# Moving the pick's key and product to another bank of PSUM, and a graph's first scores to another place in the step

**Trace summary.** The page is one execution under the profiler, slowest core; times in us unless marked ns, Lnnn a source line. Parts: engine busy times, 40 slices in busy tenths (PEclk is TensorE's granted clock), DMA queues, the critical chain, the costliest instruction groups (busy, mean ns, idle before and its releaser), DMA issues. The chain is left out here.

```text
span 4185.9 us, 66845 instructions
## 1 busy us (share of the span) xinstructions
PE 3326.6 (79%) x18330; PEld 2621.2 (63%) x18436; DVE 3301.2 (79%) x10072; ACT 1915.2 (46%) x2544; POOL 2921.6 (70%) x3105
## 2 busy tenths in 40 slices
PE   3555568887888888888888878888888887888879
PEld 2444456666666666666666666666666666766667
DVE  5777788887888878878888878887788877878755
ACT  3222244544545435444454544545454544544345
POOL 5777777776777767777777776777677777777700
PEclk9676789999999989999999999999899999999989
DMA  7455666667666666667766675667756676666623
GB/s 260 154 156 167 167 212 206 205 201 210 197 203 208 200 198 210 201 200 202 222 203 207 202 209 191 210 204 198 211 190 206 202 198 194 202 197 193 167 91 108
DMA packets 330988, 812.47 MB, mean 194 GB/s; under 512 B 67555, under 2 KB 199398, under 8 KB 297830
## 3 DMA queue, kind: packets, MB, share of 16 engines
q0 software_dynamic: 147456, 402.85, 35.2%
q1 hardware_dynamic: 130694, 359.98, 24.3%
q10 hardware_dynamic: 52704, 48.00, 3.4%
HBM read 756.02 MB, written 54.53 MB: 194 GB/s over the span
## 5 line engine op out<-in xcount | busy, mean ns | idle before, releaser
L428 POOL DMA_INDIRECT rows<-table,picks x2688 | 2549.7, 949 | 906.4 <-issue 801.4
L913 PE MATMUL att_ps<-wh,prob_t 128*128 128x257 f32 (+1 forms) x4096 | 994.8, 386 | 0.0
L530 DVE TENSOR_TENSOR update_ps<-update_ps,rows 128x256 f32<-128x256 f32 x2816 | 964.9, 419 | 0.0
L984 PE MATMUL z_ps<-gather_h,one_hot 128*128 128x256 f32 x4096 | 939.7, 389 | 6.0 <-DVE one_hot L544 5.2
L984 PEld LDWEIGHTS z_ps<-gather_h,one_hot 128*128 128x128 f32 x4096 | 783.9, 194 | 158.3 <-issue 48.0
L913 PEld LDWEIGHTS att_ps<-wh,prob_t 128*128 128x128 f32 x4096 | 751.5, 193 | 89.7
L428 POOL DMA_INDIRECT rows<-first_table,picks x384 | 363.7, 947 | 145.0 <-issue 134.6
L880 PE MATMUL nbr_ps<-ident_b,nbr_sign 128*128 128x128 bf16 x2048 | 179.3, 238 | 345.5 <-ACT nbr_sign L755 320.4
L544 DVE TENSOR_TENSOR one_hot<-z_ps,source_key 128x2048 f32<-128x2048 f32 x128 | 293.3, 2291 | 150.0 <-PE z_ps L974 146.6
L837 ACT ACTIVATE h<-x,ln_shift,ln_scale 128x256 f32<-128x256 f32 x128 | 76.8, 600 | 731.3 <-DVE ln_shift L682 731.3
L803 ACT ACTIVATE prob_t<-pt_ps 128x512 f32<-128x512 f32 x512 | 303.7, 593 | 213.3 <-PE pt_ps L905 213.1
(11 more groups left out here) (102 smaller groups left out, 4223.6 us busy)
## 6 DMA issues: line engine op xcount, KB each, us to landing
adj_pick<-adj SPq DMA_DIRECT2D x128, 1024.0 KB
adj_att<-adj SPq DMA_DIRECT2D x128, 1024.0 KB
rows<-table,picks POOLq DMA_INDIRECT x2688
x_upd<-x SPq DMA_DIRECT2D x128, 128.0 KB
x_rows<-x ACTq DMA_DIRECT2D x128, 128.0 KB, 2.5
x_att<-x_rows SPq DMA_DIRECT2D x128, 128.0 KB
out<-result ACTq DMA_DIRECT2D x128, 128.0 KB
gather_h<-table SPq DMA_DIRECT2D x7, 2048.0 KB, 18.9
```

The lines of the kernel that those rows point to most:

```text
L428: pool.indirect_dma_start(out=rows[:, slot, i * CH:(i + 1) * CH], out_offset=None, in_=first_table if "f" in stages else table, in_offset= ...
L530: written[i % 2] = done(dve.tensor_tensor(half, half, place, ALU.max))
L913: last = pe.matmul(att_ps[:, 0:CH + 1], prob_t[:, q, j, :], wh[:, bass.ds(place, 1), :], start=node_tile == 0, stop=node_tile == TILES_PER ...
L984: last = pe.matmul(row_ps, one_hot[:, node_tile, :], gather_h[:, node_tile, :], start=node_tile == 0, stop=node_tile == TILES_PER_GRAPH - 1)
```

**Timings so far.**

| what | value |
| --- | --- |
| time, median of 3 (lowest, highest) | 4187.94 us (4181.63, 4190.42) |
| profiled execution: time, span | 4187.69 us, 4185.9 us |
| TensorE matmul busy | 3326.6 us (79%) |
| VectorE busy | 3301.2 us (79%) |
| GpSimd busy | 2921.6 us (70%) |
| ScalarE busy | 1915.2 us (46%) |
| mean granted TensorE clock | 0.913 |

**Computes.**

```python
h = relu(layernorm(x))
# layer 0: of every node, the first 25 neighbours by number
vals, idx = top_k(where(adj != 0, -arange(N), -inf), 25)
agg = max over the 25 of where(valid, h[idx], -inf)      # with 0 where a node has at most 25
x = x + relu(concat([h, agg]) @ W0 + b0)
# layer 1: dense attention over the neighbours
h = relu(layernorm(x)); wh = h @ W1
e = leaky_relu(wh @ a1 [rows] + wh @ a2 [columns], 0.2)
x = x + softmax(where(adj > 0, e, -9e15), axis=2) @ wh
```

**Modification.** The pick's key and its product are put into the bank of `pt_ps`. The key is transposed ahead of the last product of the probabilities and no longer waits for the scores to be read (`leaky_made`). In a graph's first step, the scores stand on TensorE ahead of that last product, on ScalarE behind the copies of the chunks, and on VectorE right behind `make_one_hot`, ahead of the rest of the search for neighbours. In step 130 they stand on TensorE ahead of the second chunk's transposes.

```diff
-        pick_ps, row_ps = z_ps[:, 0:P], z_ps[:, 512:512 + CH]
+        pt_flat = pt_ps[:].rearrange("p a b -> p (a b)")
+        row_ps, pick_ps = pt_flat[:, 0:CH], pt_flat[:, CH:CH + P]
...
# VectorE
                 if "g" in stages:
                     make_one_hot()
+                if "c" in stages:
+                    if "t" in stages:
+                        take_off(att, slot)
+                    leaky()
+                    if "t" in stages:
+                        make_mask()
+                        take_off(att + 1, 1 - slot)
...
-                if "c" in stages:
-                    if "t" in stages:
-                        take_off(att, slot)
-                    leaky()
-                    if "t" in stages:
-                        make_mask()
-                        take_off(att + 1, 1 - slot)
                 if at(k, 0):
                     weight_constants()
...
# ScalarE
+                if "c" in stages and "t" in stages:
+                    relu()
                 if "m" in stages:
                     copy_chunk(2)
                     copy_chunk(3)
+                if "c" in stages and "t" not in stages:
+                    relu()
...
-                if "c" not in stages:
-                    attend()
+                attend()
...
-                if "c" in stages:
-                    relu()
-                    attend()
...
# TensorE, score()
-                    if "t" in stages:
-                        pe.wait_ge(row_copied, TILES)
-                    else:
-                        pe.wait_ge(row_copied, k if "c" in stages else k - 1)
+                    if "t" not in stages:
                         pe.wait_ge(mask_made, att + 1)
...
# TensorE, the step
                 if "m" in stages:
 
+                    if "g" in stages or at(k, TILES + 1):
+                        pe.wait_ge(row_copied, k - 1)
                     pe.wait_ge(prob_made, mul + 1)
                     transpose_chunk(0)
                 if "b" in stages:
                     transpose_half(k + 1, 0)
-                if "a" in stages and "c" not in stages and "t" not in stages:
+                if "a" in stages and ("c" in stages) == ("t" in stages):
                     score()
...
                 if "b" in stages:
                     pack_bytes(k + 1)
+                if "g" in stages:
+                    pe.wait_ge(picks_made, k)
+                    if "m" in stages:
+                        pe.wait_ge(pt_made, (mul + 1) * CHUNKS)
+                    else:
+                        wait(pe, row_copied, k - 1)
+                    pe.transpose(pick_ps, top_keys[:, GATHERED:PICKS].broadcast_to([P, P]), ident[:]).then_inc(pick_ps_made, 1)
+                if "c" in stages and "t" not in stages:
+                    score()
                 if "m" in stages:
                     multiply_chunk(3)
...
-                if "g" in stages:
-                    pe.wait_ge(picks_made, k)
-                    if "a" in stages:
-                        wait(pe, leaky_made, att if "c" in stages else att + 1)
-                    pe.transpose(pick_ps, top_keys[:, GATHERED:PICKS].broadcast_to([P, P]), ident[:]).then_inc(pick_ps_made, 1)
...
-                if "c" in stages:
-                    score()
```

**Effect.** Change in run time: -1.2%.

The changed kernel takes 4141.36 us (median of 4, 4130.68 to 4150.69), the kernel before 4184.78 us beside it. The ratio is 0.9884 with a 95% interval of 0.9862 to 0.9906: 1.2% faster, some 43 to 48 us.

A forecast was written before the change was run, and what follows sets the result against it. GpSimd was taken to set the pace up to about 3974 us, TensorE the tail. First-score steps, early key and tail gave about 27 + 18 + 7 = 52 us: 4188 - 52 = 4136 us, range 4100 to 4170 us.

The forecast's parts named there:

- GpSimd sets the pace until the tail: Up to about 3974 us GpSimd paces: 29.9 us a tile, 3831 us for 128 tiles; about 94 us of its waits open.
- The steps of the first scores, 25 to 30 us: Scores in mid-step take 25 to 30 us off about 40 us of GpSimd's waits behind the seven graphs' first-score steps.
- a VectorE stall of about 3 us in mid-step: In a graph's first-score step, VectorE stalls about 3 us for the scores; their read is as in any other step.
- The early key, 15 to 20 us: Early key removes most of the one-hot comparison's 146.6 us idle time, taking 15 to 20 us off some 54 us of waits.
- GpSimd's pace hides most of it: Of the one-hot comparison's 146.6 us idle time, 1.1 us a step, GpSimd's pace hides most; 15 to 20 us are gained.
- The reason for the waits ahead of the first scores: Waits of 1 to 6 us, some 54 us: picks through gather and maximum to picks two steps later take a little too long.
- the longest: GpSimd's longest waits for picks, 4.6 to 7.9 us, follow each of the seven graphs' first scores.
- The tail, 7 us: TensorE sets the end; step 130's early scores overlap VectorE's 8.73 and TensorE's 9.12 us idle time with products: 7 us less.
- The way to a slower time: Picks wait for scores in seven first-score steps; GpSimd waits 8 us more in each: 4237 us; chance of slower 0.07.
- the 56 us that this side asked: In the slower case, GpSimd's net extra waiting over the seven first-score steps, 8 us in each.
- Its second figure: The slower case's time where half of GpSimd's extra waiting in the first-score steps is hidden: 4200 us.

**Why the prediction was right, and where it was off.**

It was forecast that the change takes 52 us off, to 4136 us; it took 43 us off, to 4141.36 us (48 us by the ratio). The main cause of the gain is that GpSimd, whose gathers pace the kernel up to its tail, waits less for VectorE's picks: 113.5 us before, 74.0 us after. A graph's first scores no longer stand at the end of a step, where they held up VectorE and TensorE into the next step and cost GpSimd 39.7 us over seven graphs. After the change the steps of the first scores and those behind them cost it 8.5 us, against 40.6 us (39.7 + 0.9) before. The early key and the shorter tail bring the rest: with the key early and in the other bank, but the scores left, the kernel took 12.8 us less, and with the tail's scores alone moved 8.8 us less.

- **GpSimd sets the pace until the tail.** Right. All 128 tiles cost 24 gathers of 0.95 us and 0.30 us between them, before and after, and what was won until the last picks (28.2 us) is GpSimd's waiting (37.6 us less of it in waits of over 0.4 us) less 8.4 us by which the gathers' own busy time grew. That last term wasn't in the sum. It is the difference of two traced executions, and 5 us of it came up with the tail's scores alone moved too.
- **The steps of the first scores, 25 to 30 us.** The direction and the size of the waits are right in the whole change: 39.7 + 0.9 us before, 8.5 us after, 32 us less. But this is not what the scores bring by themselves: with the key left late they gave 23.5 us of time with the tail's share in it, and 14.2 us from the picks of tile 2 to those of tile 127. The estimate of a VectorE stall of about 3 us in mid-step was too high: it was 1.62 us in step 50, since the making of `one_hot` runs while TensorE and ScalarE prepare the scores. That holds only with the key ahead of the scores. With the scores in mid-step and the key late, VectorE idled 4.84 us for its key in step 50, 15.9 us of waits came up in the first-score steps, and the kernel took 4165.64 us.
- **The early key, 15 to 20 us.** A little too high: alone (with the other bank, whose own share no run separates) it made the kernel 12.8 us faster (4189.15 to 4176.38 us). It was forecast to take the waits off the steps ahead of a graph's first scores and off the others, 54 us of them. Those were 55.3 us before (28.7 + 26.6), 52.8 us with the key alone and 49.7 us after (31.1 + 18.6). Set against the kernel with the scores moved and the key late, it does take waits off there, 63.9 to 49.7 us, and 16.3 to 8.5 us in the first-score steps and those behind them. So where the key helps depends on what it is added to. Most of the comparison's lost idle time, 119 of 146.6 us with the key alone, didn't shorten the steps: VectorE waited for TensorE's weight product next, 91.5 us in place of 20.5, and a step's way from the maximum to the picks shrank by 0.4 us. That GpSimd's pace hides most of it was foreseen; this second wait was not.
- **The reason for the waits ahead of the first scores, that the chain from picks to picks over two steps is a little too long.** This is the step that was incomplete. In the seven steps right ahead of them, 2 MB of the graph's rows are loaded, which the prediction doesn't have, and the gathered rows land late there: VectorE idled 8.72 us for them in the one of step 49. Two of the waits there, 5.87 and 6.76 us, were in the kernel before longer than most of those behind the first scores, which it had called the longest. Without those loads the kernel took 4125.11 us, 16 us less, and the waits in these steps fell from 31.1 to 4.0 us; but 13.6 us came up in four of the steps just ahead of them, where no load stands in either kernel. Counted with the step just ahead of each, the waits fell from 33.2 to 17.5 us. So the load costs about half of them, and for the rest, and the 18.6 us of the other steps, the cause wasn't found. The chain over two steps remains possible.
- **The tail, 7 us.** Right, and 2 us too small in time. From the last picks to the end it took 8.8 us less after the change and 9.4 us less with the tail's scores moved alone in the kernel before. TensorE's idle time in it fell by 7.7 and 6.7 us, as forecast; the rest, 1.1 and 2.7 us, is less time in matmuls.
- **The way to a slower time, later picks in the first-score steps.** It exists, but it is small. The way from the maximum to the picks grew there, in step 50 from 24.8 to 25.4 us after the change and to 28.7 us with the key left late, but GpSimd lost 8.5 us over all seven steps, against the 56 us that this side asked. Its second figure, 4200 us with half of it hidden, doesn't follow from its own sum: 4188 + 28 - 7 = 4209 us.

Some of the closeness of 52 us to the 43 to 48 us measured is luck. Taken alone, the key gave 12.8 us where 18 were put down, the scores of the seven graphs about 14.7 us (23.5 - 8.8) where it was 27, and the tail 8.8 us where it was 7: 36 us together. Whether the parts help one another in all is not shown. The key alone gave 0.37% (0.26 to 0.48) and the scores with the tail's 0.54% (0.35 to 0.73), together 0.91%, and the change 1.16% (0.94 to 1.38); the difference of 0.25% is within these intervals. From the picks of tile 2 to those of tile 127 it is 6.1 + 14.2 = 20.3 us against 28.6 us, of one trace each. In the steps of the first scores the waits were 15.9 us with the key behind the scores and 8.5 us with it ahead; that much of a link between the parts is seen.

The late landing is in keeping with what the Trainium skill says in "DMA: Bandwidth & Descriptors", section "Queues, rings and completion order": each DMA engine takes turns between the queues that have work for it, packet by packet. By that rule, a load on one queue stretches the gathers of another; the traces agree in six of the seven steps, with 8.72 us of VectorE's idle time for the rows in step 49 with the load and 1.86 us without it, and 56.6 against 25.3 us over all seven. In the seventh, step 33, it idled 6.70 us with the load and 8.39 us without. The runs don't show the packets' order itself.

**What to carry to other kernels.**

When rare work moves from a step's end into its middle, put the small result that another engine waits for (here a transpose of 0.3 us) ahead of it. Idle time at one wait is worth only what the next wait leaves of it: 119 us off one wait became 71 us at the next and 12.8 us of time. When a cause is taken away, look at the neighbouring steps as well: 27.1 us of waits left the steps with the load, and 13.6 us came up in the steps before them. Where the pacing engine's waits gather in certain steps of the period, look at what else happens only in those steps, the transfers too, before the order of work is blamed.

**What the runs showed of the hardware.**

- Gathers outlast their instructions. In after, where VectorE waited over 1 us for rows, its maximum started 3.6 us (median of 66 steps, up to 9.4) after the end of GpSimd's last gather instruction for that tile. In the seven steps with the 2 MB load it was 7.4 us once and 9.3 to 12.1 us in the rest; without the loads it was still 4.6 to 9.3 us in these steps, so the load isn't all of it. The Trainium skill says in "Perfetto Trace Analysis", section "Summary: the profiler window per engine type", that the window of a DMA made by GpSimd ends when the last descriptor is generated, without the movement of the data; these delays agree with it.
- The gathers' busy time grew by 8.4 us of 2913.4 us (0.3%) with the same gathers. No run tells why, and each figure is of one traced execution; with the tail's scores alone moved, which leaves the steps before the tail as they were, it was 2918.4 us, so 5 us of the growth come up without the change to those steps.
